# GNN kernel: bias addition and PSUM evacuation of the first node stage moved from VectorE to ScalarE and GpSimd

**Trace summary.** How to read it: one execution, slowest core, us unless ns; L and a number is a source line. 1 busy time by engine, 2 the same in 40 slices (tenths; PEclk the granted TensorE clock), 3 DMA queues, 4 the chain that set the end, 5 groups by cost and what they waited for, 6 DMA issues and landing times.

```text
span 1444.2 us, 26185 instructions
## 1 busy us (share of the span) xinstructions
PE 1219.2 (84%) x6332; PEld 619.4 (43%) x6333; DVE 993.8 (69%) x2163; ACT 808.3 (56%) x1417; POOL 850.8 (59%) x725
## 2 busy tenths in 40 slices
PE   5998988898989949999999999994555299999997
PEld 4544444444444425555555444441221044444443
DVE  8888888886777714888886666662666256666663
ACT  3565666556666622444443555552666167777775
POOL 0144444444666543777777466654687457777776
PEclk9999999999999979999999999997878699999999
DMA  8756666686888765787788677775799737777772
GB/s 277 249 195 217 202 201 213 208 280 148 165 158 167 133 142 175 235 249 244 239 247 252 132 128 128 135 113 97 162 206 207 161 108 236 218 219 221 227 232 86
DMA packets 120984, 274.77 MB, mean 190 GB/s; under 512 B 12945, under 2 KB 12945, under 8 KB 120927
## 3 DMA queue, kind: packets, MB, share of 16 engines
q1 hardware_dynamic: 90462, 202.50, 44.0%
q0 software_dynamic: 30464, 71.58, 27.9%
HBM read 152.37 MB, written 121.66 MB: 190 GB/s over the span
## 4 chain that ended last, share of the span: by engine, by line
PE 29%; issue 20%; POOL 15%; DMA 12%; DVE 11%; ACT 9%; DVEq 1%; ACTq 1%; SPq 1%; POOLq 1%
PE psZ L1400 19%; DMA acc<-edge_ring,index 5%; PE psT L1438 4%; ACT act L834 4%; POOL rel_w L755 4%; POOL gring L755 4%; DMA acc<-oring 3%; DVE edge_ring L1185 3%; POOL acc L738 2%; POOL combined L654 2%; PE psZ L1484 2%; DMA xring<-acc,edge_ring 2%; ACT edge_ring L808 2%; PE psT L1472 2%; DVE oring L1259 1%
## 5 line engine op out<-in xcount | busy, mean ns | idle before, releaser
L1400 PE MATMUL psZ<-node_w,actT 128*128 128x512 f16 x2880 | 671.3, 384 | 23.6 <-DVE actT L1218 16.2
L1400 PEld LDWEIGHTS psZ<-node_w,actT 128*128 128x128 f16 x2880 | 281.8, 99 | 324.6 <-issue 31.5
L793 ACT ACTIVATE actT<-psT 128x512 f16<-128x512 f32 x336 | 199.3, 593 | 295.9 <-PE psT L1438 271.8
L1218 DVE TENSOR_TENSOR actT<-psT,actT 128x512 f16<-128x512 f32 x256 | 176.2, 688 | 240.1 <-ACT actT L793 239.5
L1400 PE MATMUL psZ<-rel_w,actT 128*128 x1152 | 268.0, 383 | 18.9 <-ACT edge_ring L868 15.0
L629 POOL DMA_INDIRECT acc<-edge_ring,index x96 | 159.1, 1657 | 144.0 <-DMA acc<-edge_ring,index 70.6
L1400 PEld LDWEIGHTS psZ<-rel_w,actT 128*128 128x128 f16 x1152 | 111.1, 98 | 138.5 <-issue 28.8
L654 POOL TENSOR_TENSOR combined<-edge_ring 128x512 f32<-128x512 f32 x64 | 81.3, 1270 | 120.1 <-DVE edge_ring L1185 120.1
L1185 DVE SCALAR_TENSOR_TENSOR edge_ring<-basis,comp,edge_ring 128x512 f32<-128x512 f32 x128 | 139.0, 1126 | 10.1 <-ACT edge_ring L808 9.9
L868 ACT ACTIVATE edge_ring<-psZ 128x512 f32<-128x512 f32 x96 | 57.3, 597 | 139.2 <-PE psZ L1484 93.1
L660 POOL TENSOR_TENSOR rel_w<-combined,rel_w 128x512 f32 x64 | 74.1, 1158 | 53.9 <-ACT rel_w L815 53.8
(11 more groups left out here) (174 smaller groups left out, 1888.5 us busy)
## 6 DMA issues: line engine op xcount, KB each, us to landing
rel_w<-acc SPq DMA_DIRECT2D x60, 516.0 KB, 4.4
acc<-zeros SPq DMA_DIRECT2D x41, 516.0 KB, 4.8
acc<-oring SPq DMA_DIRECT2D x40, 516.0 KB, 5.4
acc<-oring SPq DMA_DIRECT2D x40, 512.0 KB, 2.8
xring<-acc SPq DMA_DIRECT2D x40, 512.0 KB
xring<-in_x SPq DMA_DIRECT2D x40, 448.0 KB
gring<-in_x SPq DMA_DIRECT2D x40, 448.0 KB
gring<-acc SPq DMA_DIRECT2D x20, 516.0 KB, 5.2
```

Of the source, the lines that this page charges most:

```text
L793: sc.activation(actT[:, k % 2, 0, :], psT[:, k % 2, :], ACT.Relu if pp is C else ACT.Copy)\
L1218: ins = v.tensor_tensor(actT[:, s, 1, :], psT[:, s, :], actT[:, s, 0, :], ALU.subtract)
L1400: last = pe.matmul(psZ[:, k % ZS, :], actT[:, s, part, c * P:(c + 1) * P], weights(half, c), start=(c == 0 and part == 0 and half == 0), s ...
```

**Old kernel.**

| | before |
|---|---|
| time, median of 3 (lowest to highest) | 1441.88 us (1439.6 to 1446.27) |
| profiled execution: its time / its span | 1445.94 us / 1444.2 us |
| busy TensorE matmul | 1219.2 us (84%) |
| busy VectorE | 993.8 us (69%) |
| busy ScalarE | 808.3 us (56%) |
| busy GpSimd | 850.8 us (59%) |
| mean DMA rate | 190 GB/s |

**Computes.**

```python
h = relu(layernorm(x))
hb = einsum('nd,bdo->bno', h, basis0)
m = sum(comp0[etype][:, b, None] * hb[b][src] for b in range(4)) * weight[:, None]
h1 = relu(segment_sum(m, dst, N) + bias0 + h @ loop0)
...  # the same with basis1, comp1, bias1, loop1 on h1, without relu
x = x + h2
h = relu(layernorm(x)) @ W.T + b
x = x + relu(segment_sum(norm[:, None] * h[row], col, N))   # with self loops
```

**Change tried.** In stage A ScalarE copies each `psZ` slot to `oring`, scaled, one tile behind the products, and signals `evac_a`. GpSimd waits for that, adds the bias in place in `oring` two tiles behind, and signals `evac_v`, on which the store still waits. VectorE no longer takes part in this. TensorE takes a `psZ` slot again after ScalarE's copy. GpSimd's program in stage A becomes a row of steps over all 80 tiles, where it had been a loop over the 64 middle ones; its constant `earlier` is made at the end of the first block, and the first eight gathers of edge stage B are issued one after each step of the last block. Stages C and Z are as they were.

```diff
...
         hi_done = sem("hi_done")
         lo_done = sem("lo_done")
         product = sem("product")
+        evac_a = sem("evac_a")
         evac_v = sem("evac_v")
         evac_s = sem("evac_s")
         rectified = sem("rectified")
...
                                base=0, pattern=[[-1, P]], channel_multiplier=1).then_inc(pool_const, 1)
             pool.affine_select(out=before[:, :], in_=ones[:, :], compare_op=ALU.is_gt, fill=0.0,
                                base=0, pattern=[[1, P]], channel_multiplier=-1).then_inc(pool_const, 1)
-            pool.wait_ge(recorded, 1)
-            pool.affine_select(out=earlier, in_=ones[:, :], compare_op=ALU.is_gt, fill=0.0,
-                               base=0, pattern=[[-1, P]], channel_multiplier=1).then_inc(pool_const, 1)
-            pool.wait_ge(pool_const, 7)
-
             def hold(condition, value):
 
                 pool.wait_ge(condition, value)
...
                     pool.tensor_tensor(diag[h], ident[:, :].unsqueeze(1).to_broadcast([P, SG, P]), dst, ALU.mult)\
                         .then_inc(spread, 1)
 
-            with pool.Fori(1, R + 1) as i:
-                for k in range(U):
+            def add_bias(t, k):
+
+                if inside(t, NT):
+                    hold(evac_a, t + 1)
+                    o = A.results[k % U // GT % OS][:, k % GT, 0:D]
+                    pool.tensor_tensor(o, o, bias[0][:, :], ALU.add).then_inc(evac_v, 1)
+
+            def step_a(i, k):
+                if not isinstance(i, int):
                     compare(i, k)
+                add_bias(i * U + k - 2, k - 2)
+                if not isinstance(i, int):
                     combine(0, i, k)
-
-
-            pool.wait_ge(graph_ready, 2)
-
-            for g in range(LEAD):
-                gather(Bp, g, x, D)
+                if isinstance(i, int) and i == 0 and k == U - 1:
+                    pool.wait_ge(recorded, 1)
+                    pool.affine_select(out=earlier, in_=ones[:, :], compare_op=ALU.is_gt, fill=0.0,
+                                       base=0, pattern=[[-1, P]], channel_multiplier=1).then_inc(pool_const, 1)
+                    pool.wait_ge(pool_const, 7)
+
+            pool.wait_ge(consts_in, 80)
+            def first_gathers(k):
+                if k == 0 - U:
+                    pool.wait_ge(graph_ready, 2)
+                gather(Bp, k + U, x, D)
+
+            steps(pool, NT, U, 0, step_a, tail=2, after_last=first_gathers)
+
             def tables_stored():
                 pool.wait_ge(spares_zeroed, 48)
                 for s in range(OS):
...
                         sc.wait_ge(joined, a - 1)
                     sc.activation(act[:, c % 2, :], pp.x[q][:, j, 0:D], ACT.Relu,
                                   scale=rstd[:, c:c + 1], bias=nmean[:, c:c + 1]).then_inc(normed, 1)
+                if pp is A and inside(t - 1, NT):
+                    q, j = (k - 1) % U // GT, (k - 1) % GT
+                    if j == 0:
+                        wait(sc, stored[q % OS], 16 * (i * (XS // OS) + (k - 1) // GT // OS))
+                    sc.wait_ge(product, A.tile0 + t)
+                    sc.activation(A.results[q % OS][:, j, 0:D], psZ[:, (k - 1) % ZS, :], ACT.Copy, scale=1.0 / SCALE)\
+                      .then_inc(evac_a, 1)
                 b = t + 1
                 if pp is Z and inside(b, NT):
                     q, j = (k + 1) % pp.unroll // GT, (k + 1) % GT
...
                 lambda i, k, step=step, pp=pp: step(pp, i, k)
                 for step, pp in ((node_step, A), (edge_step, Bp), (node_step, C), (edge_step, Dp),
                                  (edge_step, Fp), (node_step, Z)))
-            steps(sc, NT, U, A.ahead, step_a, after_last=ahead_of(step_b, 4))
+            steps(sc, NT, U, A.ahead, step_a, tail=1, after_last=ahead_of(step_b, 4))
             steps(sc, ET, U, 0, step_b, tail=1)
             sc.wait_ge(added, 16 * ET)
             steps(sc, NT, U, 1, step_c, after_last=ahead_of(step_d, 4))
...
                     split_lower(pp, t + 1, k + 1)
                 if layernorm and inside(t + pp.ahead, NT):
                     tile_moments(pp, t + pp.ahead, (k + pp.ahead) % U)
-                if inside(t - 1, NT):
+                if pp is not A and inside(t - 1, NT):
                     q, j = (k - 1) % pp.unroll // GT, (k - 1) % GT
                     slots = len(pp.results)
                     if j == 0:
...
                         wait(v, pp.stored[q % slots], pp.stored_base + pp.stored_unit * (
                             i * (len(pp.x) // slots) + (k - 1) // GT // slots))
                     v.wait_ge(product, pp.tile0 + t)
-                    if pp is A:
-                        addend = bias[0][:, :]
-                    elif pp is C:
+                    if pp is C:
                         addend = pp.other[q][:, j, 0:D]
                         v.wait_ge(g_biased, i * (U // GT) + (k - 1) // GT + 1)
                     else:
...
                     before, count = last_evacuation[pp]
                     pe.wait_ge(before, count - ZS + 1 + t)
 
-            last_evacuation = {Bp: (evac_v, A.evac0 + NT), C: (evac_s, Bp.evac0 + ET), Dp: (evac_v, C.evac0 + NT)}
+            last_evacuation = {Bp: (evac_a, NT), C: (evac_s, Bp.evac0 + ET), Dp: (evac_v, C.evac0 + NT)}
 
             def turn_slot_free(pp, t):
 
...
                     last.then_inc(turned, 1)
                 t = i * pp.unroll + k
                 if inside(t, NT):
-                    slot_free(pp, t, evac_v)
+                    slot_free(pp, t, evac_a if pp is A else evac_v)
                     multiply(pp, t, k, lambda half, c: w[:, half, c, :])
                 if pp is A and isinstance(i, int) and i == 0 and k < PICK_END:
                     pick(k + A.ahead - 1)
```

**Forecast.** VectorE was taken to bound the first node stage, the limit then moving to GpSimd and its chain with ScalarE: 0.2 us off 64 looped tiles, 13 us, less 3 back, so 10 us less: 1432 us, range 1416 to 1449.

**After the run.** Slower: a run takes 3.4% more time than it did.

The changed kernel takes 1492.1 us (1489.8 to 1496.2), against 1443.7 us before in the same comparison: ratio 1.034, 95% interval 1.032 to 1.036. It is 48 us slower.

A forecast was written before the change was run, and what follows sets the result against it.

The forecast's parts named there:

- GpSimd's round of eight tiles at 28 us, so 3.5 us a tile: First node stage: additions, combining, handovers and comparison passes sum to 27.5 us, some 28 with gaps; saves 0.2 us a looped tile.
- four handovers to ScalarE's rounding: In GpSimd's 8-tile round, first node stage: four handovers to ScalarE's 0.63 us rounding in between, at about 1 us each.
- That VectorE sets the pace and loses 0.7 us a tile: First node stage: VectorE, busy 105 of 120 us, is the limit; the change takes about 0.7 us a tile off, allowing about 3.0.
- small gaps between its instructions: First node stage, 100 to 220 us: the time VectorE is not busy, beside 105 of 120 us busy, is small gaps.
- ScalarE, in order, waiting for the later combination, 1452 us: First node stage: ScalarE waits before rounding, delaying the splitting TensorE needs; 3.85 us a tile, about 1452 us; slower overall 0.20.
- ScalarE's own work: First node stage: 2.4 us a tile, rising to about 3.0 with one more 0.58 us pass over 128x512 from PSUM, gaps apart.
- The gathers and stores one step later, 3 us: Gathers for the edge stage and the stores come a step later, giving 3 us back; later stages only shift.
- The 3.70 us from which the prediction worked: First node stage before the change: 80 evacuations from 33.2 to 325.1 us, one per 3.70 us.

**Why the prediction was wrong.**

**The main cause.** The prediction was 1432 us, 10 us faster, and the kernel became 48 us slower, at 1492.1 us. GpSimd's bias addition reads SBUF, and while it does, VectorE's instructions with two SBUF operands take longer. VectorE's 128x512 base additions went from a mean of 749 to 1152 ns: those that overlap a bias addition took 0.90 to 1.90 us, the others 0.74 us. They stand in the chain in which ScalarE scales two bases, VectorE adds two, GpSimd combines and ScalarE rounds. With a fill of the same length, which only writes, in place of the addition (the bias is missing from that output), they took 749 ns again and the kernel 1461.6 us, 30.5 us less. The Trainium skill states this in "SBUF — State Buffer", section "Who interferes with whom": a VectorE instruction with two SBUF inputs contends with a GpSimd instruction that reads SBUF and not with one that only writes. These runs agree, 1152 against 749 ns. The rise in the base additions alone, (1152 - 749) ns x 64 = 26 us, comes near the 30.5 us. The wait behind them shows where it lands: from 100 to 250 us GpSimd waited 17.5 us for the base additions in the change, and 2.2 us with the fill. How many of these nanoseconds delay a tile, and how many other waits hide, was not measured.

**How the 48 us divide.** One way to take the change apart, against 1443.0 us before in that comparison (the change itself was measured against 1443.7):

| kernel | us | stage A, us a tile |
|---|---|---|
| before | 1443.0 | 3.70 |
| ScalarE's copy, no addition | 1449.6 | 3.79 |
| the same, with a 1.27 us fill on GpSimd | 1461.6 | 3.95 |
| the change | 1492.1 | 4.29 |

In this order 6.6 us come with the copy, 12.0 with GpSimd's time, 30.5 with its reading. (The fill was left out of the first eight tiles, so its share is slightly understated.) The shares depend on the order. With VectorE's evacuation as before and only an addition of the same size on GpSimd, the kernel took 1490.6 us, so the addition brings 47.5 us by itself and the copy hardly anything on top. With the copy moved to the end of ScalarE's step, and no addition, it took 1445.0 us, against 1444.5 before in that comparison, so most of the 6.6 us come with the copy's place.

**The step that failed: GpSimd's round of eight tiles at 28 us, so 3.5 us a tile.** The round was added up from 23.5 us of GpSimd's own work and 4 us of handovers to ScalarE. Its own work came out right. The addition was priced at 1.27 us (1.33 measured), and at nothing for any other engine. In the looped tiles a round now takes 35.8 us, the distance from the products behind PE's 3.67 us wait at 157.9 us to those behind the next one at 193.8 us; it was 30.3 us before. The 150 us from 100 to 250 us are 4.2 such rounds, and GpSimd's time in one divides as follows (us; each total of 150 us divided by 4.2):

| part of GpSimd's round | predicted | measured |
|---|---|---|
| its own work (97.0 us) | 23.5 | 23 |
| four handovers to ScalarE's rounding (27.6 us) | 4 | 6.6 |
| waiting for VectorE's base additions (17.5 us) | 0 | 4.2 |
| waiting for VectorE's comparisons (7.8 us) | 0 | 1.9 |

So the sum lacks three things. GpSimd's wait for the comparisons is the smallest. The handovers take 27.6 / 17 = 1.6 us each and not 1; in the kernel before they took 33.4 / 20 = 1.7 us already. And the cost of the addition's reading fell on VectorE, in instructions that the change did not touch, and came back to GpSimd as a wait. With the fill, GpSimd waits 2.2 us for the base additions in 150 us, and a round takes 32.5 us.

**That VectorE sets the pace and loses 0.7 us a tile.** Not borne out. With the copy on ScalarE and no addition on GpSimd at all, VectorE was relieved as planned, and the kernel took 1449.6 us; with the copy moved to the end of ScalarE's step 1445.0 us, the time before. The time in which VectorE was not busy was taken for small gaps between its instructions. Of the 18.5 us that it was idle from 100 to 250 us, 12.0 were waits for ScalarE: 8.6 for the upper part, 3.4 for the scaled bases. With the evacuation gone, the wait for the scaled bases rose from 3.4 us to 22.6 us (or 13.9 us with the late copy) in 150 us. With the late copy PE's wait for VectorE's lower part stayed at 10.1 us. That VectorE alone never held the tile is not shown, since ScalarE got 0.58 us a tile more in these runs. TensorE was busy 107.0 of 120 us before and 107.8 with the late copy, so at most its 13 idle us of each 120 were to be had from any relief. Which link holds the remaining waits was not isolated.

**ScalarE, in order, waiting for the later combination, 1452 us.** This way to the slower side was named, and it is real: ScalarE waited 13.8 us over 17 roundings where it had been 11.0 over 20. Its size was about right: all of GpSimd's added time, with the fill, costs 12.0 us. It is not where most of the loss comes from. (ScalarE's own work was put at 2.4 us a tile before the change; 73 busy of 120 us at 3.70 a tile is 2.25. The sum does not use it.)

**The gathers and stores one step later, 3 us.** This is about what the last eight tiles lost: from the first of their evacuations to the last they took 21.4 us where they had taken 17.9, and ScalarE's copy waited there once, 3.3 us, for a store. The 64 looped tiles went from 3.79 to 4.46 us each, 43 us in all, and hold nearly all of the rest. (The 3.70 us from which the prediction worked are the mean over all 80 tiles.) The slack for the stores is thin: with the addition placed behind the combining, the copy waited 8.5 us for the store and VectorE 18.5 us for loads from 100 to 250 us, and the time rose to 1501.2 us.

**The TensorE clock.** It adds to the loss. In the change the granted clock from 100 to 220 us was 0.94 where it was 0.97. After a PE wait of 3.67 us, twelve products took 4.44 us, against the usual 2.75: the granted clock was 1.00 from 190.0 to 194.0 us, while PE was mostly idle, 0.53 from 194.8 to 198.0 us (close to the level of 1.2 instead of 2.4 GHz), and 1.00 again from 198.2 us. Of the recorded blocks of twelve from 100 to 290 us, five took 4.4 to 5.3 us, together 10 us above the usual; before, two did (4.1 and 4.4 us), together 3 us. Scaled from these 190 us to the looped tiles, that is an estimated 15 against 4 us, so at most some 11 us of stage A's 47 can be put to this, and less as far as other waits hide it.

**What to carry to other kernels.**

Work moved to GpSimd can cost more than its own duration. List the instructions of VectorE with two SBUF operands in that stage, and expect each that overlaps a reading GpSimd instruction to stretch by up to that instruction's length; if they stand in a chain between engines, the chain pays. The profile before had the sign of it: the group of base additions showed a mean of 749 ns in the first node stage and 1126 ns over both stages, and in the second node stage, where GpSimd makes 2.4 us additions, single ones took up to 2.9 us. The stretch by itself is not yet a loss: from 560 to 700 us these additions had a mean of 1467 ns, and a tile of that stage took 3.14 us; what it costs there, no run shows. And an engine busy for 88% of a stage is not shown to be its limit; look whether its work stands between two others that wait for it, since work taken away may only uncover a wait. A step in a sum that is a handover between engines is best priced by the wait that the profile before already shows for it.

**What the runs showed of the hardware.**

Even the shortest instruction is caught: VectorE's 128x2 multiplication of means by deviations took at least 0.14 us, and 1.08 us beside GpSimd's 1.15 us subtraction. The bias addition is not needed for that: with ScalarE's copy and no addition it took up to 1.07 us. In the stretch from 560 to 700 us of the kernel before, this is what VectorE's base additions looked like (duration ns min/median/max):

```profile
L1185 DVE SCALAR_TENSOR_TENSOR edge_ring<-basis,comp,edge_ring x42: 739/746/2860, 570.1 to 699.0; 128x512 f32<-128x512 f32 x42
```

The median is undisturbed and the longest is nearly four times as long, so a mean or a maximum has to be looked at where a median hides the overlap. GpSimd is hit as well, but less: the bias additions had a mean of 1325 ns beside a median of 1272. VectorE's instructions with one operand in PSUM did not stretch (677 ns for the lower part, 679 before).
